# Keys and values of two small-head attentions made in the first steps and kept in DRAM; norm on GpSimd; layer 3 feed-forward takes its raised rows by transfers

### Which function is being tuned?

```python
x = x + tanh(g_xattn[0]) * L0_xattn(layernorm(x), ctx, ctx, ...)
x = x + tanh(g_ffn[0]) * L0_ffn(layernorm(x), ...)
...
x = x + tanh(g_xattn[2]) * L2_xattn(layernorm(x), ctx, ctx, ...)
x = x + tanh(g_ffn[2]) * L2_ffn(layernorm(x), ...)
x = x + tanh(g_xattn[3]) * L3_xattn(layernorm(x), ctx, ctx, ...)
x = x + tanh(g_ffn[3]) * L3_ffn(layernorm(x), ...)
...
# L2_xattn (L3_xattn: no biases, rotary turn of q and k)
qh = (q @ Wq.T + bq).reshape(b, s, 16, 8).transpose(0, 2, 1, 3)
kh = (k @ Wk.T + bk)...   # k = v = ctx
vh = (v @ Wv.T + bv)...
probs = softmax(einsum('bhqd,bhkd->bhqk', qh, kh) / sqrt(8))
out = einsum('bhqk,bhkd->bhqd', probs, vh) ... @ Wo.T + bo
# L3_ffn: rows 1 to 16 of x of each sequence, taken in pairs, make a low-rank addition to W1 and W2
lt = x[:, 1:17, :]; even = lt[:, ::2, :]; odd = lt[:, 1::2, :]
m1 = (even[:, :4, :, None] * odd[:, :4, None, :]).reshape(b, 512, 128)
h = gelu(x @ W1.T + scale * einsum('bsd,bhd->bsh', x, m1) + b1)
```

### Which lines change?

- New `Ahead`: in steps 2 to 9 of the front, chunk by chunk (4 tiles each), TensorE makes the keys and values of a2 and a3 from the context, ScalarE copies three results, VectorE turns the keys of a3 and GpSimd adds the two parts; four transfers of 256 KB store a chunk to DRAM. The stage buffers are rooms that the attention of layer 1 uses later, so its first tile waits for the stores.
- `SmallHeads.load` brings a chunk back by five transfers, two chunks deep. a2 and a3 project only queries; the values' product now comes ahead of the scores. The turn of the queries goes from VectorE to ScalarE (copy) and GpSimd (multiply, add).
- The norm of a2 and a3 goes from VectorE to GpSimd, one step earlier. On VectorE the residual, the maxima and the subtraction of a step come first, and reciprocal and scaling after them; the stages' order on VectorE is changed.
- f3: the raised rows come by two transfers from the normed tile, the selecting product and its copy go.
- The scaling of the convolution taps goes from GpSimd to ScalarE, the weight products of layer 1 are grouped otherwise and start two steps later, and the loads are reordered (not shown below).

```diff
+    def pool_norm(self, pool, t):
+        n, g = self.n, self.base + t
+        pool.wait_ge(n.rstd_done, g + 1)
+        if t == 0:
+            pool.wait_ge(n.xh_done, g)
+        if g >= 2:
+            pool.wait_ge(n.xtr_done, g - 1)
+        self.nc.gpsimd.tensor_scalar(n.xh[t % 2][:, :], self.core.x(t), n.mv[t % 2][:, 0:1],
                                      n.rstd[t % 2][:, :], ALU.subtract, ALU.mult).then_inc(n.xh_done, 1)
...
+class Ahead:
...
+    def make_keys2(self, pe, c):
+        pe.wait_ge(self.core.x_ctx_loaded[c], 32)
...
+        if c >= 1:
+            pe.wait_ge(self.copied, 3 * c)
+        self.nc.tensor.matmul(self.banks(c)[0], self.k["l2_wkT"], self.context(c), start=True, stop=True)\
+            .then_inc(self.made, 1)
...
+    def make_values(self, pe, c, n):
+        out = self.banks(c)[1 + n]
...
+        for a in range(XCHUNK):
+            last = self.nc.tensor.matmul(out[:, a * P:(a + 1) * P], self.core.ctx(c * XCHUNK + a),
+                                         self.k[("l2_wv", "l3_wv")[n]], start=True, stop=True)
+        last.then_inc(self.made, 1)
+    def make_keys3(self, pe, c):
+        if c >= 1:
+            pe.wait_ge(self.turned, 2 * c)
+        self.nc.tensor.matmul(self.banks(c)[3], self.k["l3_wkT"], self.context(c), start=True, stop=True)\
...
+        self.nc.tensor.matmul(self.banks(c)[4], self.k["l3_wkrT"], self.context(c), start=True, stop=True)\
...
+    def copy(self, act, c, n):
...
+        act.wait_ge(self.made, 5 * c + n + 1)
+        if n == 0 and c >= 2:
+            act.wait_ge(self.stored, 64 * (c - 1))
...
+            self.nc.scalar.copy(to, self.banks(c)[n]).then_inc(self.copied, 1)
+    def turn(self, dve, c):
+        for n, bank in enumerate(self.banks(c)[3:]):
+            dve.wait_ge(self.made, 5 * c + n + 4)
...
+            self.nc.vector.tensor_tensor(self.parts[c % 2][n], bank.rearrange("p (a s) -> p a s", a=XCHUNK),
+                                         self.k["rope_k"][:, n, :].unsqueeze(1).broadcast_to([P, XCHUNK, P]),
...
+    def add(self, pool, c):
+        pool.wait_ge(self.turned, 2 * c + 2)
+        if c >= 2:
+            pool.wait_ge(self.stored, 64 * (c - 1))
...
+        self.nc.gpsimd.tensor_tensor(self.stage[c % 2][3].rearrange("p (a s) -> p a s", a=XCHUNK), a, b, ALU.add)\
...
+    def store(self, sp, c):
+        if c >= 1:
+            sp.wait_ge(self.stored, 64 * c)
+        sp.wait_ge(self.copied, 3 * c + 3)
+        sp.wait_ge(self.added, c + 1)
...
+        for kept, part in ((self.keys[0, c], keys2), (self.values[0, c], values2),
+                           (self.values[1, c], values3), (self.keys[1, c], keys3)):
+            sp.dma_start(kept, part).then_inc(self.stored, 16)
...
+        if c is not None:
+            ahead.make_keys2(pe, c)
...
+        if c is not None:
+            ahead.make_values(pe, c, 0)
+        more_weights(later.multiply, pe, g, 0)
...
+        if b3 == 0:
+            pe.wait_ge(ahead.copied, 3 * ahead.CHUNKS)
+            pe.wait_ge(ahead.turned, 2 * ahead.CHUNKS)
...
+        if b3 == 0:
+            act.wait_ge(ahead.stored, 64 * (ahead.CHUNKS - 1))
...
+        if b3 == 0:
+            dve.wait_ge(ahead.stored, 64 * ahead.CHUNKS)
...
+        b4, f3, c = at(B, g, 4), at(F, g, 3), ahead.chunk(g, 1)
+        if c is not None:
+            ahead.add(pool, c)
...
+        self.V = [k["l1_att"][:, 4 * P + i * n:4 * P + (i + 1) * n]
...
+        self.K = [core.T[:, 0, n * XCHUNK * P:(n + 1) * XCHUNK * P] for n in range(2)]
...
+    def load(self, sp, layers, n):
...
+        if n >= 2:
+            kd_ready, pv_done = layers[(n - 2) // chunks].kv_read
+            used = XCHUNK * ((n - 2) % chunks + 1)
+            sp.wait_ge(kd_ready, used)
+            sp.wait_ge(pv_done, used)
+        sp.dma_start(self.K[n % 2], self.keys[n // chunks, n % chunks]).then_inc(self.loaded, 16)
+        kept = self.values[n // chunks, n % chunks].rearrange("p (a j v) -> p a j v", a=XCHUNK, j=2)
...
+                sp.dma_start(self.V[n % 2][64 * j:64 * j + 64, :, b, j, 0:8, :].rearrange("p a e m -> p a (e m)"),
+                             kept[64 * b:64 * b + 64, :, j, :]).then_inc(self.loaded, 16)
...
+                pool.wait_ge(q_copied, t + 1)
+                nc.gpsimd.tensor_tensor(qs[p], qs[p], k["rope"], ALU.mult).then_inc(q_turned, 1)
...
+                nc.gpsimd.tensor_tensor(Q[p][:, :], qs[p][:, 0, :], qs[p][:, 1, :], ALU.add).then_inc(q_ready, 1)
...
-            pool.wait_ge(q_ready, t + 1)
+            if t % XCHUNK == 0:
+                H.wait_loaded(pool, i, t)
...
+            kt = H.K[t // XCHUNK % 2][:, t % XCHUNK * P:(t % XCHUNK + 1) * P]
...
-                QK[p][:, 1, :].rearrange("p (b k) -> p b k", b=NB).unsqueeze(2).broadcast_to([P, NB, 4, SEQ]),
+                kt.rearrange("p (b k) -> p b k", b=NB).unsqueeze(2).broadcast_to([P, NB, 4, SEQ]),
...
+            S.pool_norm(pool, s - 1)
...
-            nc.tensor.matmul(psQK[:, 2 * P:3 * P], k[w + "wqrT"][:, :], xT[p][:, :], start=True, stop=True)
-            nc.tensor.matmul(psQK[:, 3 * P:4 * P], k[w + "wkrT"][:, :], ctxT, start=True, stop=True)
-        nc.tensor.matmul(psQK[:, P:2 * P], k[w + "wkT"][:, :], ctxT, start=True, stop=True)\
-            .then_inc(qk_done, 1)
-    def project_v(pe, t):
-        for b in range(NB):
-            for j in range(2):
-                last = nc.tensor.matmul(psX[64 * j:64 * j + 64, 2 * P + b * P:2 * P + (b + 1) * P],
-                                        core.ctx(t)[:, 64 * b:64 * b + 64], k[w + "wvT2"][:, j, :],
-                                        start=True, stop=True)
...
+        if t % XCHUNK == 0:
+            H.wait_loaded(pe, i, t)
...
         if live(s, 7):
             transpose_p(pe, s - 7, (s - 7) % 2, 0)
+        if live(s, 9):
+            out_project(pe, s - 9, (s - 9) % 2)
         if live(s, 4):
-            project_qk(pe, s - 4, s % 2)
...
             transpose_p(pe, s - 7, (s - 7) % 2, 1)
+            values(pe, s - 7, (s - 7) % 2)
         if live(s, 5):
             scores(pe, s - 5, (s - 5) % 2)
-        if live(s, 6):
-            project_v(pe, s - 6)
-        if live(s, 7):
-            values(pe, s - 7, (s - 7) % 2)
...
-        if live(s, 4) and not rotary:
...
-            nc.scalar.activation(QK[p][:, 1, :], psQK[:, P:2 * P], ACT.Identity, bias=k[w + "bk"][:, :])\
-                .then_inc(q_ready, 1)
-        if live(s, 6):
-            t, p = s - 6, s % 2
-            for hf in range(2):
-                act.wait_ge(sub_done, 2 * t + hf + 1)
-                nc.scalar.activation(E[p][:, hf, :], E[p][:, hf, :], ACT.Exp).then_inc(exp_done, 1)
-        if live(s, 7):
-            copy_p(s - 7, (s - 7) % 2, 1)
-        if live(s, 6):
-            act.wait_ge(v_done, s - 5)
+            act.wait_ge(q_done, t + 1)
+            if rotary:
+                if t >= 2:
+                    act.wait_ge(q_ready, t - 1)
+                nc.scalar.copy(qs[p].rearrange("p n s -> p (n s)"), psQK[:, 0:2 * P]).then_inc(q_copied, 1)
...
+        if live(s, 7):
+            copy_p(s - 7, (s - 7) % 2, 1)
...
-            nc.scalar.copy(V[p][:, :, :, 0:8], psX[:, 2 * P:4 * P].rearrange("p (b h e) -> p b h e", b=NB, e=8))\
-                .then_inc(v_copied, 1)
...
-        nc.vector.tensor_tensor(rc[p][:, :, :], qk, k["rope"][:, 0, :, :], ALU.mult)
-        nc.vector.tensor_tensor(rs[p][:, :, :], qk_swapped, k["rope"][:, 1, :, :], ALU.mult).then_inc(qk_read, 1)
...
+            for hf in range(2):
+                act.wait_ge(sub_done, 2 * t + hf + 1)
+                nc.scalar.activation(E[p][:, hf, :], E[p][:, hf, :], ACT.Exp).then_inc(exp_done, 1)
...
     def vector(dve, s):
-        if live(s, 2):
-            S.ln_norm(dve, s - 2)
-        if live(s, 4) and rotary:
-            rotate(dve, s - 4, s % 2)
-        if live(s, 9):
-            S.add_residual(dve, s - 9, psO[:, 0:P], load_gate(k, gate))
         if live(s, 5):
-            maxima(dve, s - 5, (s - 5) % 2)
+            maximum(dve, s - 5, (s - 5) % 2, 0)
+            maximum(dve, s - 5, (s - 5) % 2, 1)
+        if live(s, 8):
+            S.add_residual(dve, s - 8, psO[:, 0:P], load_gate(k, gate))
+        if live(s, 5):
...
             S.bn_first(dve, s - 1)
-        t, p = s - 7, (s - 7) % 2
-        if live(s, 7):
+        if live(s, 6):
+            t, p = s - 6, s % 2
             dve.wait_ge(pv_done, t + 1)
             if t >= 2:
                 dve.wait_ge(on_done, t - 1)
...
+    def load_up(sp, t):
+        p = t % 2
+        sp.wait_ge(S.n.xh_done, B + t + 1)
+        if t >= 2:
+            sp.wait_ge(h_done, t - 1)
+        for b in range(NB):
+            sp.dma_start(up[p][16 * b + 1:16 * b + 34 * 3 + 2:34, :], xh[p][64 * b + 1:64 * b + 8:2, :])\
+                .then_inc(up_loaded[p], 16)
...
-        nc.tensor.matmul(psA[:, P:2 * P], k["sel_token"][:, :], xh[p][:, :], start=True, stop=True)
...
+        pe.wait_ge(up_loaded[p], 32 * (t // 2 + 1))
...
-        if live(s, 3):
```

(162 more changed lines are left out.)

223 lines of the change are left out of this document (122 added, 101 removed).

### Where does the old version spend its time?

One profiled execution on the slowest core, in us unless ns is written; L12 is line 12 of the kernel. 1 busy time (PEld: TensorE's weight loads), 2 busy tenths in 40 slices (PEclk: granted clock), 3 DMA queues, 4 the chain that ended last, 5 costly groups with the idle time before them and its releaser, 6 DMA issues.

```text
span 1145.4 us, 32361 instructions
## 1 busy us (share of the span) xinstructions
PE 1073.7 (94%) x11172; PEld 816.3 (71%) x11172; DVE 872.4 (76%) x2899; ACT 698.3 (61%) x1773; POOL 481.0 (42%) x582
## 2 busy tenths in 40 slices
PE   3679999999999999999999979999998999999999
PEld 2566666666666666665576668888787888878887
DVE  3458888888888888754688879898789999954553
ACT  2237777777777777765344458887555666654443
POOL 2645555556555555412344433332335455411110
PEclk9999999999999999999999999999999999999999
DMA  5112000000000000000000000000000000000000
GB/s 195 38 56 100 2 2 2 2 2 2 2 2 2 2 2 2 1 1 1 1 1 2 1 2 3 3 3 3 2 2 2 3 3 2 3 7 20 16 20 20
DMA packets 19680, 15.22 MB, mean 13 GB/s; under 512 B 9793, under 2 KB 17986, under 8 KB 19138
## 3 DMA queue, kind: packets, MB, share of 16 engines
q1 hardware_dynamic: 19522, 13.17, 3.8%
HBM read 11.03 MB, written 2.10 MB: 11 GB/s over the span
## 4 chain that ended last, share of the span: by engine, by line
PE 62%; POOL 15%; DVE 9%; issue 9%; ACT 3%; DMA 1%; SPq 0%; POOLq 0%; DVEq 0%; ACTq 0%
PE banks L760 10%; PE banks L1428 5%; POOL E L864 5%; PE banks L1442 5%; PE banks L772 5%; POOL hidd L674 5%; PE banks L1415 4%; PE banks L1401 3%; PE banks L1801 3%; POOL hidc L1144 3%; PE banks L1779 2%; DVE f_u L665 2%; DVE a_ssum L854 2%; DVE E L842 2%; PE banks L752 2%
## 5 line engine op out<-in xcount | busy, mean ns | idle before, releaser
L170 POOL TENSOR_TENSOR rstd<-var,minus_half 128x1 f32<-128x1 f32 x192 | 106.5, 555 | 201.0 <-DVE var L163 201.0
L752 PE MATMUL banks<-context,AT 128*128 128x128 f32 x1024 | 132.0, 278 | 0.0
L752 PEld LDWEIGHTS banks<-context,AT 128*128 128x128 f32 x1024 | 124.4, 195 | 0.6
L760 PE MATMUL banks<-B,context 128*64 128x512 f32 x512 | 120.1, 605 | 0.0
L864 POOL TENSOR_TENSOR E<-E,a_rinv 128x512 f32<-128x512 f32 x64 | 66.6, 1061 | 117.8 <-DVE a_rinv L859 117.8
L1494 ACT COPY PT<-banks 128x512 f32<-128x512 f32 x128 | 74.7, 583 | 51.4 <-PE banks L1428 51.3
L814 ACT COPY pack_l_att<-banks 128x512 f32<-128x512 f32 x128 | 75.2, 587 | 46.8 <-PE banks L760 46.8
L1365 POOL TENSOR_TENSOR Kd<-QK,pack_others 128x512 f32<-128x512 f32 x64 | 67.2, 1050 | 75.9 <-DVE rmax L1556 73.4
L805 ACT COPY T<-banks 128x512 f32<-128x512 f32 x128 | 75.0, 587 | 38.2 <-PE banks L752 37.2
L1556 DVE TENSOR_REDUCE rmax<-banks 128x8 f32<-128x512 f32 x128 | 82.5, 686 | 17.1 <-PE banks L1415 17.0
L674 POOL TENSOR_TENSOR hidd<-hidd,f_u 128x512 f32<-128x512 f32 x64 | 81.5, 1274 | 30.5 <-DVE f_u L665 26.4
(11 more groups left out here) (229 smaller groups left out, 2867.7 us busy)
## 6 DMA issues: line engine op xcount, KB each, us to landing
pack_others<-in_others SPq DMA_DIRECT2D x1, 2767.0 KB, 9.6
residual<-in_x SPq DMA_DIRECT2D x8, 256.0 KB, 3.2
context<-in_ctxT SPq DMA_DIRECT2D x8, 256.0 KB, 3.5
pack_l_att<-in_l_att SPq DMA_DIRECT2D x1, 2048.0 KB, 13.6
f_beside<-f_steps SPq DMA_DIRECT2D x128, 0.2 KB
out_x<-residual SPq DMA_DIRECT2D x16, 128.0 KB, 1.8
pack_l_ffn<-in_l_ffn SPq DMA_DIRECT2D x1, 1536.0 KB, 8.7
pack_first<-in_first SPq DMA_DIRECT2D x1, 324.0 KB, 3.1
```

The lines of the kernel that those rows point to most:

```text
L170: self.nc.gpsimd.tensor_tensor(n.rstd[t % 2][:, :], n.var[t % 2][:, :], minus_half[:, :], ALU.pow).then_inc(n.rstd_done, 1)
L752: last = self.nc.tensor.matmul(self.psM[j % 2][:, h * P:(h + 1) * P], self.k["AT"][:, 4 * j + h, :], self.core.ctx(t), start=True, stop=True)
L760: last = self.nc.tensor.matmul(self.psM[m % 2][64 * j:64 * j + 64, :], self.core.ctx(t)[:, 64 * b:64 * b + 64], self.k["B"][:, j, q4:q4 + ...
```

### How fast was the old version?

| what | value |
|---|---|
| time, median of 3 runs | 1147.47 us (1147.23 to 1147.59) |
| profiled execution, its own time | 1147.37 us |
| its span in the profile | 1145.4 us |
| TensorE (PE) matmuls busy | 1073.7 us, 94% |
| VectorE (DVE) busy | 872.4 us, 76% |
| ScalarE (ACT) busy | 698.3 us, 61% |
| GpSimd (POOL) busy | 481.0 us, 42% |
| mean granted TensorE clock | 0.994 of full speed |
| transfers | 15.22 MB |

### What happened to the run time?

Slower: a run takes 1.5% more time than it did.

The changed kernel takes 1164.78 us (median of 4 runs, 1162.76 to 1166.91) against 1147.53 us of the kernel before beside it: ratio 1.0151, 95% interval 1.0133 to 1.0169, so about 17 us slower. The profiled execution took 1162.76 us, its span is 1161.0 us.

What follows compares the result with a forecast made beforehand. The prediction took the small-head stages to bound the kernel's second half, with VectorE and TensorE full or nearly so. It summed 19 + 29 + 8 - 17 = 39 us less, giving 1108 us, between 1085 and 1132.

Steps and rivals of the forecast that it cites:

- 3.4 us (layer 2) and 3.6 us (layer 3): Small-head stages: new time per tile, with VectorE at about 3.3 us in both after work leaves it.
- 48 us (19 and 29): Small-head stages: gain of 0.6 x 32 = 19 us in layer 2 and 0.9 x 32 = 29 us in layer 3.
- The 4.0 us read as the old period of layer 2: Layer-2 stage before the change: VectorE's 55 instructions in 20 us, 11 per tile, make about 4.0 us per tile.
- The named way to end slower: Eight first steps each 5 us longer, GpSimd holding layer 3 at 4.5 us: 40 paid, 27 gained, about 1160 us.
- 17 us were charged: First steps: 35 to 45 us of TensorE plus copies, turns and 8 MB of stores; half to two thirds hidden.
- 8 us were forecast: Layer-3 feed-forward: one token-selecting product goes, 12.6 us busy with overlap, taken as 8 us gained.

### Why was the prediction wrong?

The forecast was 1108 us, 39 us less; the kernel took 1164.78 us, 17 us more.

**The main cause.** The change closed a dependency ring through four engines in both small-head stages. VectorE computes the statistics of a coming tile's norm behind the reciprocal and the scaling of an older tile, and with its new order that reciprocal waits for the values' product of TensorE's current step. The norm (0.56 us of power and 0.80 us of subtracting and scaling on GpSimd) can only follow, TensorE's next step needs its result before the transposes, and these lead to the next values' product. Only one step lies between making and using the statistics, and VectorE's part falls at the end of it: no slack. The ring takes 4.66 us per tile in layer 2 and in layer 3, against 4.21 us and 4.45 us before. This is shown by one edit: with two small statistics operations (aggregate and epsilon) moved ahead of the reciprocal, and nothing else changed, the kernel took 1130.63 us, 34 us less than the changed kernel and 1.45% less than the kernel before. With the order left alone and half of the columns left out of GpSimd's norm, the norm got 0.22 us shorter, the period fell by 0.21 us in both stages, and the kernel took 1152.71 us.

**The step that failed: a period taken from busy time.** The forecast took VectorE's busy time per tile, subtracted what left it, and called 3.4 us (layer 2) and 3.6 us (layer 3) the new period. This is a lower bound only. It counted what the engines do, and not which operation waits for which across the step boundary. The diff showed it: reciprocal and scaling moved one step nearer to the values' product, and aggregate and epsilon were left between and behind them. The stages were to give 48 us (19 and 29) and cost 14 us (9.1 and 4.6). The Trainium skill's page Perfetto Trace Analysis, section Optimization Strategy, says to find the gaps of the engine that one works on and the semaphore that it waits for there; here the trace agrees, since TensorE was busy 82% and VectorE 77% between 700 and 800 us, and the list of waits named the members of the ring.

**The second part of the same step.** With the ring open the stages still need 4.05 us, not 3.4 to 3.6. VectorE's ten operations fill that time: the five small ones, which the kernel before interleaved in 0.82 us, take 1.43 us in one turn and 1.32 us in the next, as most of them stand right behind the one that they wait for. Putting the norm back on VectorE in that kernel cost 28 us (1158.26 us), so moving it to GpSimd was right. But with the same ten operations reordered so that they hide their hand-overs the kernel took 1128.9 us, hardly less than 1130.63 us: by its trace TensorE's transposes, ScalarE's copies of them, the values' product and the scores, which follow one another, then take 3.97 us. The two stages together gave 23 us there, not 48. So the gain forecast for these stages was not reached by either order without the ring. The 4.0 us read as the old period of layer 2 was itself too low: the instructions of one 20 us stretch gave 4.0, the timeline 4.21.

**The named way to end slower was near in its number only.** It gave 1160 us, by long first steps and a GpSimd too loaded in layer 3. GpSimd's load is not it: it waits 2.2 us per tile in layer 2, layer 2 slowed more than layer 3, and the kernel of 1130.63 us leaves GpSimd the same work.

**The first steps: about right in size, partly by another way.** 17 us were charged for making keys and values there, as TensorE work, copies and stores that do not hide. The last score maximum of layer 1's attention came 13.1 us later (551.3 instead of 538.2 us). Layer 0's transposes show when: 6.9 us by their ninth (101.64 instead of 94.74 us), 13.0 us by the tenth. In between, the first maximum of layer 1's attention waits 5.2 us for the store of the last chunk, whose buffers it reuses; the forecast had waits for stores only in its way to end slower. Behind it TensorE, busy 0.74 of 5 us between 105 and 110 us, was granted 0.52 of its full clock between 110 and 115 us, so nearly all at the lower of its two levels (1.2 and 2.4 GHz); the kernel before had 1.00 all through from 90 to 115 us. These causes are read from the trace and not tried by a run.

**The feed-forward of layer 3: right.** 8 us were forecast for the selecting product that goes. A tile there takes 3.82 us instead of 4.04, 7 us over 32 tiles, and from the last maximum of layer 3 to the end the time fell by 8.8 us.

**The loads do not hold the stages up.** They grew from 15.22 to 31.89 MB, but in layer 2 TensorE waited only 0.8 us in 100 us for the loads of the values.

### What carries over to other kernels?

Before a gain is read from busy time, write down the order of operations of every engine in one step of a pipeline and follow a tile's operands through it: an operation placed behind a wait hands that wait on to all that follows, and the period is the longest ring, not the fullest engine. Where no engine is full and the period still got longer, look for such a ring; the list of waits names its members. Small operations that feed the next step's first instruction belong ahead of anything that waits for this step's last.

### What did the runs show of the hardware?

GpSimd's norm of 128 columns takes 0.80 us and of 64 columns 0.58 us: halving the columns saved about a quarter.

In the kernel with the norm put back on VectorE, the norm took 0.35 us in layer 2 and 0.74 us in layer 3, where GpSimd's multiply (933.38 to 934.11 us) started 0.07 us ahead of it; it ended 0.08 us after that. The Trainium skill's page SBUF — State Buffer, section Who interferes with whom, says that GpSimd and a VectorE tensor_scalar in a two-port mode take turns on a shared pair of ports, the first holding it for its whole instruction. The trace agrees as far as it goes: the norm seems held off until the multiply is done, and not merely slowed. In which mode the norm ran no trace shows.

Two other VectorE operations were not lengthened by a GpSimd operation beside them in the changed kernel: the statistics took 0.28 us with and without one, the residual addition, which reads a bank, 0.34 and 0.35 us.
